# Two routed sums moved ahead of the last shared outputs on VectorE, in a two-layer gated block on one core

## The diff under test

VectorE's order at the end of the program is changed: the routed sum of batch 0 now stands ahead of the shared output of tile 5, and that of batch 1 ahead of the shared output of tile 6. No instruction is added or taken away, and none on another engine is touched.

```diff
             s_mul(5)
             s_mul(6)
             s_mul(7)
+            routed_sum(0)
             s_out(5)
+            routed_sum(1)
             s_out(6)
-            for b in range(B):
-                routed_sum(b)
+            routed_sum(2)
+            routed_sum(3)
             dve.wait_ge(s["out_done"], B)
             s_out(7)
```

## What the kernel has to compute

```python
# last layer: 8 experts, top 2, and a shared expert twice as wide (F = 176, FS = 352)
y = jnp.einsum('te,teh->th', cw, expert_out).reshape(b, s, h)      # two experts per token
y = y + _swiglu_mlp(x, sw_gate, sw_up, sw_down).reshape(b, s, h)   # shared expert
...
x = x + jnp.tanh(g_ffn[1]) * _L1_ffn_ref(_layernorm(x, axis=-1), ...)
return x
```

## The kernel as it stood

| what | value |
|---|---|
| time, median of 3 runs (lowest to highest) | 662.93 us (662.05 to 663.04) |
| the profiled execution: its own time, its span | 664.85 us, 663.0 us |
| TensorE busy | 566.6 us, 85% of the span |
| VectorE busy | 488.3 us, 74% |
| GpSimd busy | 434.9 us, 66% |
| ScalarE busy | 370.3 us, 56% |
| mean granted TensorE clock | 0.96 |

### Profiler output for the unedited kernel

The page is one execution under the profiler, slowest core; times in us unless marked ns, Lnnn a source line. Parts: engine busy times, 40 slices in busy tenths (PEclk is TensorE's granted clock), DMA queues, the critical chain, the costliest instruction groups (busy, mean ns, idle before and its releaser), DMA issues.

```text
span 663.0 us, 9745 instructions
## 1 busy us (share of the span) xinstructions
PE 566.6 (85%) x2736; PEld 425.0 (64%) x2736; DVE 488.3 (74%) x1070; ACT 370.3 (56%) x830; POOL 434.9 (66%) x424
## 2 busy tenths in 40 slices
PE   4787787975697588999998979989999999879995
PEld 3443443632354467777777767878887886659984
DVE  4678779887998668786898787897668773644544
ACT  2976877568264284447743448644454458425651
POOL 1077768778486787667766967768877788533450
PEclk9988988977899798999999999999999999999999
DMA  8696001100001000000000000024000040025215
GB/s 304 272 358 215 0 0 65 64 0 0 1 0 33 0 1 0 1 1 0 1 1 1 25 9 1 0 86 151 17 1 1 6 138 2 1 89 161 81 65 198
DMA packets 13227, 39.00 MB, mean 59 GB/s; under 512 B 2768, under 2 KB 9296, under 8 KB 11576
## 3 DMA queue, kind: packets, MB, share of 16 engines
q1 hardware_dynamic: 11160, 33.12, 14.8%
q0 software_dynamic: 1872, 5.13, 2.2%
q10 hardware_dynamic: 144, 0.13, 0.1%
HBM read 32.20 MB, written 15.56 MB: 72 GB/s over the span
## 4 chain that ended last, share of the span: by engine, by line
PE 39%; DVE 17%; issue 6%; ACT 3%; POOL 2%; SPq 1%; DMA 1%; DVEq 0%; ACTq 0%; POOLq 0%
PE ps L503 12%; PE ps L721 6%; PE ps L746 5%; PE ps L757 5%; DVE hs L1516 3%; PE ps L709 2%; PE ps L733 2%; PE ps L793 2%; DVE rr L1488 1%; ACT work L1105 1%; DVE stage L1508 1%; DVE hs L1521 1%; PE ps L835 1%; DVE work L1532 1%; DVE st L1256 1%
## 5 line engine op out<-in xcount | busy, mean ns | idle before, releaser
L1105 ACT ACTIVATE work<-ps,hs,rq 128x256 f32<-128x256 f32 x128 | 71.1, 560 | 105.2 <-DVE hs L1521 105.2
L1731 POOL TENSOR_TENSOR work<-work,bcz 128x512 f32<-128x512 f32 x64 | 81.9, 1290 | 21.9 <-DVE work L1347 21.8
L576 PE MATMUL ps<-work,nwin 128*128 128x512 f32 x128 | 73.6, 660 | 9.8 <-DVE stage L1353 7.1
L1776 POOL TENSOR_TENSOR work<-work 128x512 f32<-128x512 f32 x60 | 62.4, 1040 | 28.2 <-ACT work L1098 27.8
L1516 DVE TENSOR_REDUCE hs<-ps 128x2 f32<-128x512 f32 x64 | 44.0, 688 | 42.6 <-PE ps L721 42.5
L757 PE MATMUL ps<-G,work 128*128 128x256 f32 x256 | 67.8, 388 | 3.8 <-DVE work L1532 3.4
L1098 ACT COPY work<-ps 128x512 f32<-128x512 f32 x64 | 37.7, 590 | 59.3 <-PE ps L503 59.2
L1796 POOL TENSOR_TENSOR work<-work,hs 128x512 f32<-128x512 f32 x64 | 66.7, 1042 | 1.3 <-DVE hs L1526 1.3
L746 PE MATMUL ps<-work,ctxn 128*128 128x256 f32 x256 | 67.0, 384 | 0.0
L721 PE MATMUL ps<-stage 128*128 128x256 f32 x256 | 65.9, 380 | 0.4 <-DVE work L1347 0.4
L503 PE MATMUL ps<-rA,xT 128*128 128x512 f32 x192 | 56.1, 428 | 9.5 <-DVE x L1446 3.2
(11 more groups left out here) (276 smaller groups left out, 1433.5 us busy)
## 6 DMA issues: line engine op xcount, KB each, us to landing
slots<-in_fill SPq DMA_DIRECT2D x8, 1032.0 KB, 18.4
eraw<-in_gu SPq DMA_DIRECT2D x1, 2816.0 KB
stage<-in_w SPq DMA_DIRECT2D x2, 1024.0 KB, 9.4
G<-in_Wo SPq DMA_DIRECT2D x1, 2048.0 KB, 12.5
eraw<-by_slot SPq DMA_DIRECT2D x4, 512.0 KB, 5.1
G<-slots SPq DMA_DIRECT2D x13, 129.0 KB, 2.1
work<-slots SPq DMA_DIRECT2D x10, 129.0 KB, 2.1
sraw<-in_sh SPq DMA_DIRECT2D x1, 1088.0 KB
```

The lines of the kernel that those rows point to most:

```text
L576: pe.matmul(ps[:, Y_BANK, :], nwin[:, P - CH - CH * jj:2 * P - CH - CH * jj], hC[n % HC], start=(jj == 0), stop=(jj == JT - 1)).then_inc(s ...
L1105: act.activation(Pb[n % 4][:, qt, :], ps[:, n % 2, qt * S:qt * S + S], ACT.Exp, bias=hs[:, n % 4, 2 + qt:3 + qt], scale=rq[:, (n // GRP) % ...
L1731: pool.tensor_tensor(hC[n % HC], hb[n % HB], Cs[hf], ALU.mult).then_inc(s["hc_done"], 1)
L1776: pool.tensor_tensor(psq[p % 2], praw[p % 4], praw[p % 4], ALU.mult).then_inc(s["psq_done"], 1)
```

## On the chip

The edit hardly moved the run time (-0.29%).

The changed kernel took 661.16 us in the median of 22 runs (659.80 to 663.59); the kernel before took 663.04 us beside it (22 runs, 661.95 to 665.45). The ratio is 0.9971, with a 95% interval of 0.9962 to 0.9980: 1.9 us less, between 1.3 and 2.5. The profiled execution has a span of 660.4 us, where that of before had 663.0.

The account below looks back on a forecast made before the run. VectorE was taken to bound the end; from 652.18 us four sums (5.34) and two shared outputs (0.48 each, about 0.03 waiting) start tile 7's output near 658.55 instead of 660.36, 1.8 us earlier: 661.1 us, range 660.5 to 662.0.

Parts of the forecast that it names:

- VectorE sets the end: At the program's end: VectorE bounds the kernel, as TensorE's last product is over 3.35 us before VectorE takes it up.
- put a sum into each gap: VectorE's idle gaps of 1.05 and 0.82 us: one routed sum of 1.34 us goes into each, so both should fill.
- The data were there: Loads for the moved sums: first lands at 651.2 us, wanted 652.2; second at 653.1, longest 654.5, wanted near 654.0.
- The rival: Earlier first output transfers slow loads three and four; sums stall about 3 us, time near 664 us; slower had chance 0.03.
- The term that was mis-sized: Shared outputs of tiles 5 and 6 on VectorE: 0.48 us each with about 0.03 of waiting, within a 1.8 us gain.
- Two smaller slips: VectorE's routed sums: the first starts at 652.18 us, when the third product ends, and four sums take 5.34 us.
- The spread: Whole kernel: the runs before spread by 1 us, which was called most of the doubt.

## Afterwards

### Why the prediction was right, and which term was a little off

**The main cause.** The kernel became 1.9 us faster (ratio 0.9971, 0.9962 to 0.9980) because two of the four routed sums now run in two gaps of 1.05 and 0.82 us in which VectorE had waited for TensorE's down products of tiles 5 and 6, and because VectorE's chain from its third product to the last shared output ends the kernel. That stretch fell from 8.70 to 6.65 us, and what follows it stayed at 2.6 to 2.7 us. Of the 2.05 us, 1.87 are the two gaps; the other 0.18 are two overlaps of 0.09 us, as each moved sum starts before the operation ahead of it has ended (651.49 against 651.58, 653.21 against 653.30).

**VectorE sets the end.** The prediction said so because TensorE's last product was over 3.35 us before VectorE took it up. That held: with the sums moved the product is over 1.30 us before its use, still off the path. With only the first sum moved the stretch was 7.37 us, with only the second gap filled 7.79 us, each within 0.02 us of what the gaps give. The intervals of these two kernels' ratios (0.9991, 0.9977 to 1.0005, and 0.9995, 0.9983 to 1.0007) hold those gains but also hold no change, so for half the change it is the trace and not the time that shows the gain. Their medians fell by 0.17 and 0.79 us, where the stretch fell by 1.33 and 0.91; the noise can hold that difference, and no run shows whether it does.

**It is the place that counts, not the amount of work.** The prediction put a sum into each gap and counted only what did not fit. With two useless additions put into the first gap of the old order, 1.44 us of VectorE's time (651.59 to 653.03), the stretch was 8.69 us against 8.70 and the ratio 1.0003 (0.9989 to 1.0016): work in the gap is free.

**The data were there.** The prediction worked out landings at 651.2 us for the first load and about 653.1 for the second (654.5 at the longest), against 652.2 and 654.0 where they were wanted. For the second it took the median and the longest time of all four loads; in the trace of the kernel before, the second load itself landed 4.4 us after its issue at 648.03, at about 652.4, so the margin was wider than it said. In the changed kernel the first sum began before the third product's row had ended (651.49 against 651.58), and the second sum began 0.39 us after the shared output's start, with no waiting time.

**The rival did not come.** The prediction's way to a slower time was that earlier outputs slow the last loads. They do overlap: the first output was issued at 652.92 us and the fourth load landed at about 655.0. But no slowing of the loads by it is shown: the slowest took 6.7 us instead of 6.5, and 6.8 where useless additions were put into the old order and the outputs left after the last landing. The fourth load was wanted at 656.25, 1.2 us after it was there. It is the first output that landed later, after 2.7 us instead of 2.1, and that delay stays off the path. The Trainium skill, in "DMA: Bandwidth & Descriptors", section "Issuing engines are not separate DMA queues", says that transfers run on the same DMA engines and interleave, whichever engine started them; here SyncE started both the loads and this output, and the 2.7 us fit such interleaving without proving it. Nor did the earlier outputs help: with the first output held back until the second sum was done, the ratio was 0.9968 (0.9952 to 0.9985).

**The term that was mis-sized.** The prediction gave each of the shared outputs of tiles 5 and 6 a term of 0.51 us, its duration of 0.48 with 0.03 of waiting, and so a stretch 1.8 us shorter. It is 2.05 us. A shared output whose product is ready takes only 0.39 us of the chain (652.82 to 653.21), as the next addition starts before its row has ended; twice 0.12 us is the difference. Two smaller slips cancel: the first sum started 0.44 us after the third product's start instead of 0.52, and the four sums took 5.42 us instead of 5.34.

**The spread.** The prediction took the spread of the runs to be 1 us, from three runs. Over 22 runs the kernel before spread over 3.5 us and the changed one over 3.8 us. The median landed at 661.16 us, where 661.1 was said, but that closeness is partly luck: the gain in time is known only to within 1.3 to 2.5 us, and 12 of the 22 single runs lay outside the stated range of 660.5 to 662.0. In six traces, of this kernel, the one before and the four experiments, the third product starts between 649.28 and 651.66 us, so much of the spread lies ahead of the stretch that was changed.

### What to carry to other kernels

Where an in-order engine ends the kernel, read its idle times back from its last unbroken run, and pull into them any work behind whose data have already landed: each gap is worth what fits in it, and the overflow of one gap can be taken up by the next. Check by the issue and landing rows that the moved work's data are there, and that the operations it passes are not soon needed elsewhere (here a bank that TensorE wanted only 1.5 us later). A gain of 0.3% is best read from the stretch in the trace and then confirmed by many runs, as single runs spread by more than that.

### What the runs showed of the hardware

On VectorE an operation whose semaphores were all raised earlier starts before the row ahead of it ends: in the changed kernel the shared output of tile 5 starts 0.61 us after the start of a 0.69 us addition (652.21 to 652.82). Where the shared output waits for that addition's own semaphore, as tile 7's does, it starts 0.73 us after the start of the same kind of addition (656.97 to 657.70). Between the two additions of a sum, where the second waits for the first, it is 0.72 us (651.49 to 652.21). So a wait on the operation just ahead costs 0.11 to 0.12 us here. The Trainium skill, in "VectorE: DVE Perf Modes", section "The DRAIN you can't avoid", says that a next operation that isn't held starts earlier, with which these rows agree. It also reports a chain of copies in which a semaphore after each cost nothing extra; for the additions of this case the measured 0.11 to 0.12 us decides.
